# Second layer's first chunks: where GpSimd mixes chunks 1 and 2, and when ScalarE does its copies

### What is the reference?

```python
xn = layernorm(x)
s = causal_attention(xn, WQ, WK, WV)
g = silu(experts(xn))                # router picks 1 of 8 experts, relu squared, 512 wide
x = x + s * g                        # "mixing": x_tok += g_all * s_tok
xn = layernorm(x)                    # second layer from here
value = x2 @ W_value + b_value       # x2 is xn; only the first 14 tokens of a sequence are sampled
off, aw = x2 @ W_off + b_off, softmax(x2 @ W_attn + b_attn)      # 16 heads x 4 points
s = sum over points of aw * bilinear(value, position + off)      # weights are hat functions relu(1 - |d|)
s = (s @ W_out + b_out) @ W_proj + b_proj
top2 = top_k(softmax(x2 @ gate.T + gate_b), 2)
h_e = relu(x2 @ wi.T + bi + (x2 @ lora_A[e].T) @ lora_B[e].T)
g = silu(sum over e in top2 of (p1 + p2) * (h_e @ wo.T + bo))
x = x + s * g
```

### What was edited?

In the first chunk of the second layer, GpSimd mixes chunk 2 ahead of chunk 0's sum over points, instead of after it. The multiplication of chunk 1's mixing moves from ahead of chunk 0's deviation to behind it and behind the shift. ScalarE does the distances of chunk 0's second part where it did before, then the copies of chunk 1's transposed rows, of the choices and of the row values, and only then the hats of that second part.

```diff
--- before.py
+++ after.py
@@ -591,12 +591,15 @@
                 c = 2 * b + k
                 for part in range(2):
                     sample_weights(c, k, part)
+                if first:
+                    mixed(c + 2)
                 sum_points(c)
                 if not first:
                     product(c - 1)
                     finish(b - 1 + k, 1 - k)
+                    if last < 1:
+                        mixed(c + 2)
                 if last < 1:
-                    mixed(c + 2)
                     deviation(GROUPS + c + 2)
 
             def mixed_shift(c):
@@ -607,10 +610,9 @@
                 pool.tensor_scalar(shift[:, :], shift[:, :], -1.0, None, ALU.mult).then_inc(shift_ready, 1)
 
             mixed(0)
-            gated(1)
             deviation(GROUPS)
             mixed_shift(0)
-            mix_x(1)
+            mixed(1)
             deviation(GROUPS + 1)
             mixed_shift(1)
 
@@ -777,10 +779,10 @@
                 if last == ROW_PARTS[part][1]:
                     ins.then_inc(abs_ready, 1)
 
-            def hats(c, k, part):
+            def hats(c, k, part, begun=False):
 
                 first, last = ROW_PARTS[part]
-                if part == 1:
+                if part == 1 and not begun:
                     distances(c, k, part)
                 act.wait_ge(abs_ready, len(ROW_PARTS) * c + part + 1)
                 act.activation(sample_rows(k, first, last), sample_rows(k, first, last), ACT.Relu, bias=1.0, scale=-1.0).then_inc(hat_ready, 1)
@@ -882,11 +884,12 @@
             distances(0, 0, 0)
             point_exps(0)
             hats(0, 0, 0)
-            hats(0, 0, 1)
+            distances(0, 0, 1)
             xT_out(1, 1)
             chosenT_out(0)
             act.wait_ge(bias_rows_ready, 1)
             row_values_out(0)
+            hats(0, 0, 1, begun=True)
             act.wait_ge(s_kept, 1 + TILES)
             distances(0, 0, 2)
             chunk(0, 0, first=True)
```

### What did one profiled run look like?

The page is one execution under the profiler, slowest core; times in us unless marked ns, Lnnn a source line. Parts: engine busy times, 40 slices in busy tenths (PEclk is TensorE's granted clock), DMA queues, the critical chain, the costliest instruction groups (busy, mean ns, idle before and its releaser), DMA issues.

```text
span 406.9 us, 8512 instructions
## 1 busy us (share of the span) xinstructions
PE 375.5 (92%) x2233; PEld 278.9 (69%) x2234; DVE 305.0 (75%) x902; ACT 249.9 (61%) x563; POOL 237.4 (58%) x237
## 2 busy tenths in 40 slices
PE   6798888999999999999967897899999999999996
PEld 2676656777789999999846545566665657575746
DVE  3976898878747555655696788777989898999663
ACT  1366546657734443434536996296877969595953
POOL 1640004777607666666554635958869596959570
PEclk9899999999999999999998999699999999999999
DMA  8699003111135666665160000000000000000001
GB/s 242 189 270 147 3 28 96 53 45 47 45 96 161 199 193 193 187 192 158 50 176 16 2 0 1 0 27 0 28 1 20 8 0 26 0 26 0 27 1 52
DMA packets 33179, 30.58 MB, mean 75 GB/s; under 512 B 3089, under 2 KB 26386, under 8 KB 33026
## 3 DMA queue, kind: packets, MB, share of 16 engines
q1 hardware_dynamic: 30450, 25.41, 23.8%
q0 software_dynamic: 2272, 4.67, 3.3%
q10 hardware_dynamic: 432, 0.20, 0.2%
HBM read 20.93 MB, written 9.34 MB: 74 GB/s over the span
## 4 chain that ended last, share of the span: by engine, by line
PE 63%; DVE 16%; ACT 9%; issue 8%; SPq 1%; DMA 1%; POOL 0%; DVEq 0%; ACTq 0%; POOLq 0%
PE psum L1060 9%; PE psum L1052 8%; PE psum L1181 7%; PE psum L1176 5%; PE psum L1187 5%; PE psum L1207 5%; PE psum L1124 3%; PE psum L971 3%; PE psum L984 2%; PE psum L960 2%; DVE hidden L1384 2%; DVE score L1386 2%; PE psum L1217 2%; PE psum L928 2%; ACT v_tok L776 2%
## 5 line engine op out<-in xcount | busy, mean ns | idle before, releaser
L499 POOL DMA_INDIRECT xs_sorted<-xn_tok,slot x32 | 35.4, 1106 | 49.6 <-DVE slot L1369 40.2
L518 POOL DMA_INDIRECT g_rows<-ys,row_token x39 | 41.7, 1070 | 29.2 <-POOL row_token L510 8.4
L697 ACT ACTIVATE score<-score,nmax 128x1024 f32<-128x1024 f32 (+7 forms) x32 | 24.8, 775 | 33.7 <-DVE nmax L1387 33.6
L1060 PE MATMUL psum<-projT_sb,hT 128*128 x312 | 42.5, 279 | 0.1
L1052 PE MATMUL psum<-xsT,g_all 128*128 128x128 f32 x312 | 42.3, 279 | 0.1
L825 ACT ACTIVATE projT_sb<-psum,cols 128x512 f32<-128x512 f32 x32 | 22.0, 686 | 31.4 <-PE psum L1181 31.2
L984 PE MATMUL psum<-v_tok,probT 128*128 128x128 f32 (+1 forms) x288 | 39.2, 282 | 1.5 <-DVE s_tok L1399 0.9
L737 ACT ACTIVATE xnT_stage<-psum 128x128 f32<-128x128 f32 x39 | 10.8, 277 | 46.2 <-PE psum L1060 41.8
L1052 PEld LDWEIGHTS psum<-xsT,g_all 128*128 128x128 f32 x312 | 37.8, 191 | 1.9 <-issue 1.5
L1060 PEld LDWEIGHTS psum<-projT_sb,hT 128*128 128x128 f32 x312 | 37.9, 192 | 0.9 <-issue 0.3
L984 PEld LDWEIGHTS psum<-v_tok,probT 128*128 128x128 f32 x288 | 35.4, 194 | 4.3 <-DVE s_tok L1399 1.9
(11 more groups left out here) (210 smaller groups left out, 928.5 us busy)
## 6 DMA issues: line engine op xcount, KB each, us to landing
g_all<-in_fc SPq DMA_DIRECT2D x39, 256.0 KB, 2.9
xs_sorted<-zeros SPq DMA_DIRECT2D x1, 2515.5 KB, 24.2
xs<-xs_sorted SPq DMA_DIRECT2D x39, 64.5 KB, 2.4
x_tok<-in_x SPq DMA_DIRECT2D x4, 512.0 KB, 7.3
projT_sb<-in_projT SPq DMA_DIRECT2D x1, 2048.0 KB, 9.4
g_all<-g_rows SPq DMA_DIRECT2D x8, 256.0 KB, 3.9
out<-probT SPq DMA_DIRECT2D x4, 256.0 KB, 2.2
out<-score SPq DMA_DIRECT2D x3, 256.0 KB, 2.3
```

Source lines behind the costliest of these rows:

```text
L499: pool.indirect_dma_start(out=xs_dram, out_offset=bass.IndirectOffsetOnAxis(ap=slot[:, i:i + 1], axis=0), in_=xn_tok[:, i, :], in_offset=N ...
L518: pool.indirect_dma_start(out=g_dram, out_offset=bass.IndirectOffsetOnAxis(ap=row_token[v][:, :], axis=0), in_=ys[u][:, :], in_offset=None ...
L1060: ins = pe.matmul(tile_of(bank[6 + u % 2], 0), tile_of(hT[u % 2], k), projT_sb[:, bass.ds(at + k * D, D)], start=(k == 0), stop=(k == HB - 1))
```

### What were the times without the change?

| what | value |
|---|---|
| time, median of 3 runs | 407.87 us (407.76 to 410.31) |
| the profiled execution's own time, its span | 408.77 us, 406.9 us |
| busy, share of the span: PE (TensorE matmul) | 375.5 us, 92% |
| DVE (VectorE) | 305.0 us, 75% |
| ACT (ScalarE) | 249.9 us, 61% |
| POOL (GpSimd) | 237.4 us, 58% |
| chain that ended last: PE, DVE, ACT, issue | 63%, 16%, 9%, 8% |
| clock granted to TensorE, mean over the span | 0.983 of full speed |

### Faster or slower?

Run time went down by 1.1%.

The changed kernel takes 403.89 us (median of 19 runs, 402.79 to 408.06), the kernel before 408.75 us in the same sessions (19 runs, 407.16 to 410.31). The ratio is 0.989 with a 95% interval of 0.9875 to 0.9905, so it is 1.1% or about 4.5 us faster. Forecast were 403.0 us. The profiled execution took 405.21 us with a span of 403.4 us, 1.3 us above the median.

A forecast was written before the change was run, and what follows sets the result against it. From about 215 us the chain of waits was taken to run through TensorE; 0.7 + 1.0 + 1.6 + 2.6 = 5.9 us saved, less 1 us, gave 403.0 us, between 401.0 and 406.3.

The forecast's parts named there:

- discount of 1 us: Taken off the 5.9 us sum, as VectorE and GpSimd gain only about 3 us in chunk 1 and may bind later.
- Early mixing: Chunk 2's mixing in GpSimd's idle time before chunk 0's point sum no longer stalls VectorE in the choices: 1.6 us.
- The copies ahead of the hats: Copies TensorE needs for chunk 0's masks no longer stand behind the second hats of 1.06 us: 1.0 us.
- The clock: With TensorE's 2.85 us gap before turning chunk 2 cut to some 1.2 us, the full clock should hold: 2.6 us.
- chunk 1's multiplication: On GpSimd, moved behind chunk 0's deviation, it holds a less urgent VectorE operation than the 384-column attention one: 0.7 us.
- A gap of 1.5 us cost no clock: Support for the clock holding at chunk 2's turn: a gap of 1.5 us at 230 us had cost no clock.
- The way to a slower kernel: Chunk 2's mixing holds VectorE's point logits and feed-forward sums 2.6 us, clock drops again: some 409.5 us; slower, chance 0.06.

### Why the prediction came out nearly right, and where it was wrong

The forecast was 403.0 us (401.0 to 406.3), 4.9 us less after a discount of 1 us from a sum of 5.9; measured were 403.89 us, or about 4.5 us less by the ratio 0.989. The main cause is that ScalarE and VectorE free TensorE 2.6 us earlier at the start of the second layer (1.1 and 1.5 us), and that the kernel no longer pays for the low clock that follows its longest wait, which is worth some 1.0 us more: from chunk 0's to chunk 2's low-rank matmuls it took 49.89 us before and 47.37 us after, and 1.1 us more came ahead of that. That 403.0 and 403.89 us lie so close is in part luck: by the traces the terms come to 0.1 for the multiplication, 1.1 for the copies, 1.5 for the wait and 2.3 for the clock, less 1.3 that chunk 1 took back, or 3.7 us, where the forecast had 4.9. The terms for the multiplication and the clock were too large, and 0.8 us of the measured gain has no term.

- **Early mixing, forecast 1.6 us of wait: right, and for the reason given.** The forecast was that VectorE would no longer be held by GpSimd in the choices. The stretch from chunk 0's low-rank matmul to TensorE's transposes of chunk 2 (its turn) fell from 20.98 to 19.45 us, and the wait ahead of the turn from 2.85 to 1.31 us. With two idle repeats of the multiplication put behind the point sum, chunk 2 still being mixed early, the stretch was 20.98 us again and the kernel took 0.9918 of before, as with the mixing itself put back (0.9922). So the gain is VectorE's freedom in the choices and not that chunk 2 is ready.
- **The copies ahead of the hats, forecast 1.0 us: right.** From ScalarE's low-rank copy to chunk 0's low-rank matmul four profiles with the later hats have 11.37 or 11.38 us (11.64 where they were the only edit), and four without have 12.46 or 12.47 us (in a fifth a low clock blurs it). Put back, they cost 0.9926 against 0.989.
- **The clock, forecast 2.6 us: the mechanism holds, the size did not reach the end.** Keeping TensorE busy with idle matmuls in the kernel before, with all waits as they were, held the clock at 1.00, brought chunk 1's matmul 2.6 us earlier, and the kernel to 0.9972, 1.1 us (0.4 to 1.9). In the changed kernel the lead of 4.9 us in chunk 1 shrank to 3.6 us in chunk 2. VectorE's weighting waits for ScalarE's hats, which gained 1.1 us only, then falls under GpSimd's and takes 3.55 us instead of 2.15, and VectorE binds. All four profiles with the mixing early and nothing loaded behind it have 47.33 to 47.37 us from chunk 0 to chunk 2, whether the clock held behind the turn or fell for some us. The clock is therefore worth what early mixing does not already bring, 1.0 us in this pair of profiles: 49.89 less 47.37 is 2.5 us, 1.5 of it the wait. The split depends on which is counted first, since the kernel before with only the clock held has 47.33 us too. The forecast's mistake was to add the two: 1.6 us of wait and 2.6 us of clock are 4.2 us (3.2 after its discount) for a stretch in which either alone, and both together, brought 2.5 to 2.6 us.
- **The step that failed outright: chunk 1's multiplication, forecast 0.7 us by holding "a later, less urgent operation".** The 0.79 us that the forecast compared with is no mean of wider operations but of all widths from 128 to 1024 columns; unheld, 384 columns take 0.56 us. In three of the five kernels with the multiplication early that operation was held as forecast (1.37 to 1.54 us); in two the one just before it was (1.48 us). But VectorE's later operation is just as urgent. Chunk 0's turn came 0.9 us earlier (it starts 12.05 to 12.35 us behind the 768-column subtraction in kernels with the multiplication later, 13.2 in most without), but then VectorE's maximum was held from 0.69 to 1.49 us, ScalarE's exponential waited for it, and the copy of the turned rows started 2.27 us behind the turn instead of 1.48. Of 0.9 us some 0.1 is left, with an uncertainty of 0.3 us, by which profiles with the same order differ ahead of the turn: where the clock held throughout, the stretch up to ScalarE's low-rank copy takes 17.73 us with the multiplication later and 17.80 us without. Yet alone it ran at 0.9978 and its removal from the changed kernel cost 0.27%, each about as much as its uncertainty. That difference isn't explained by its own stretch and stays open.
- **The discount of 1 us for VectorE and GpSimd: the right kind, and 0.3 us too small in the profile.** The forecast took off 1 us because these two might bind later. The lost 1.3 us, the same as in the point on the clock, lie in chunk 1 as foreseen. That it starts at ScalarE's third hats was not foreseen.
- **"A gap of 1.5 us cost no clock": true of that execution only.** With early mixing alone the clock fell to 0.50 behind a wait of 1.76 us at the same place, and behind the turn's wait of 1.31 us, at which it held in the changed kernel.
- **The way to a slower kernel,** that chunk 2's mixing, now earlier, would hold VectorE's point logits and sums, did not come. The mixing ran from 236.99 to 239.6 us, when VectorE summed TensorE's results, whose first sum waited 1.69 us for TensorE.

The stalls agree with the Trainium skill, "SBUF — State Buffer", section "Who interferes with whom": VectorE and GpSimd share a pair of ports that one instruction holds until it ends, and a VectorE operation with two inputs in SBUF, or a cast, can need it. Here a comparison with two such inputs took 1.26 us instead of 0.18, and a cast 1.10 instead of 0.17, each ending within 0.05 us of a GpSimd instruction. The page adds that an operation with at most one input there, outside certain modes, does not contend; VectorE's four sums of the feed-forward, with one input in PSUM and one in SBUF, took 0.74 us each under GpSimd's work in chunk 1, within the 0.73 to 0.75 us that all 32 of them took in the kernel before.

What stays open is some 0.8 us: the stretches explain 3.7 us, and the measured gain is 4.5 with an uncertainty of 0.6. The mean granted clock was 0.984 in 59 executions of the kernel before and 0.9925 in 19 of the changed one. That is about 7 us less at half clock, the length of the low stretch in chunk 1 before, but where it fell in unprofiled executions can't be seen. Clock lost elsewhere, as at 12 to 16 us and at 215 us, may carry the 0.8 us; that isn't shown.

### What carries over to other kernels?

When GpSimd idles ahead of an operation and is then busy beside short VectorE operations on the critical path, move its independent work into the idle time: the gain is what those operations stop waiting, here 1.5 us, and it can be proved by putting a dummy load back. Before counting a move that frees one operation, look up which operation it will hold instead, and who waits for that one. Count waits and a low clock together and don't add their prices: the clock's saving ends where the next engine binds, and a single profile can't price it, as the low clock behind one and the same wait of 2.85 us cost 1.3 to 3.0 us in five profiles (5.85 to 7.50 us for what takes 4.54 us at full clock), so stretches between marks of several kernels are the better comparison.

### What did the runs show of the hardware?

- TensorE's clock fell from the 2.4 GHz level to the 1.2 GHz one behind waits of 2.85, 1.76 and 1.31 us, and did not behind waits of 1.51 and 1.65 us for the masks, nor behind the same wait of 1.31 us in two other kernels. Eleven idle bf16 matmuls (0.21 us each) in a wait of 2.85 us held it.
- How much of the clock a program gets varies by execution: the mean over the span was 0.979 to 1.000 in 19 of the changed kernel. At 12 to 16 us it was 0.54 to 0.61 in five profiles and 1.00 in five, and none of the three edits sorts them, as each occurs in both groups. The Trainium skill, "TensorE: Matmul & The Clock Gate", section "What's actually happening", says likewise that the switching is not tied to the program's start and varies by run.
- A low clock costs TensorE only where TensorE binds: behind the turn it stretched 5.0 us to 6.2 us with mixing 2 early, and the chunk after took that much less (21.66 us against 22.92).
